# A decoder block on eight cores: the order of the loads ahead of a 24-step loop

## The edit

The loads ahead of the loop are put in another order. The moving rows of the second batch (`load_mov(1)`) and the stationary rows go ahead of the output weights; the gate and convolution weights that step 0 of the loop issued (`load_zr(3)`, `load_wx(7)`) are issued ahead of the loop; and the second broadcast (`load_eb(1)`) goes behind them and behind `load_wo(2)`. Beside this some pairs of semaphores are merged into one counter with two thresholds (`v` and `a_neg` into `dt_in`, `a_exp` and `ecs` into `exps`, `p_b` and `p_c` into `p_bc`, `p_mean` into `p_sum`, `fvar` and `fpow` into `xvar` and `xpow`); each wait is for the same event as before. Shown are the loads and one merged pair.

```diff
             load_eb(0)
             load_wx(X_RAW + 2)
+            load_mov(1)
+            load_sta(slice(BATCH, PAIRS), "sta_in2")
             load_wo(1)
-            load_sta(slice(BATCH, PAIRS), "sta_in2")
+            load_zr(Z_RAW)
+            load_wx(W_AHEAD + 2)
+            load_wo(2)
             load_eb(1)
-            load_wo(2)
-            load_mov(1)
             load_wo(3)
 
             for k in range(PAIRS):
-                if k + Z_RAW < PAIRS:
+                if k >= 1 and k + Z_RAW < PAIRS:
                     load_zr(k + Z_RAW)
-                if k + W_AHEAD + 2 < PAIRS:
+                if k >= 1 and k + W_AHEAD + 2 < PAIRS:
                     load_wx(k + W_AHEAD + 2)
...
-            act.wait_ge(s["v"], 1)
+            act.wait_ge(s["dt_in"], 2)
             act.activation(dt[:], v[:], ACT.Abs).then_inc(s["soft"], 1)
```

More of the change, by code:

```diff
@@ L112, in program @@
             "wo_in0 wo_in1 wo_in2 wo_in3 rows_out ec_out sta_in sta_in2 mov_in0 mov_in1 eb_in0 eb_in1 xw_in fw_in "
-            "y_out fill squared mean_sq pow xs x_tr x_hi x_lo aux_hi aux_lo a_exp a_neg p_dt p_b p_c bc_sb c_split "
-            "p_g g_sb v soft dt cum cum_hl ecs edge dd mask trig_d trig_a ctx_tr ctx_sb ctx_dup p_k krope_t krope_u "
+            "y_out fill squared mean_sq pow xs x_tr x_hi x_lo aux_hi aux_lo exps p_dt p_bc bc_sb c_split "
+            "p_g g_sb dt_in soft dt cum cum_hl edge dd mask trig_d trig_a ctx_tr ctx_sb ctx_dup p_k krope_t krope_u "
             "krope k_tr k_raw k_sb p_v v_sb wx_hi wx_lo p_x conv tap diff decay gd m zh_hi zh_lo p_z sz p_out p_in "
             "ce y sq ssq gate p_init p_xt xt p_sum two_x r1 ln ln_var x1 x1_tr x1_sb p_q rope_t rope_u rope q_tr "
-            "q_sb xb v2 kbd p_s mx sub ex p_pt pt p_av rec at p_at at_sb p_xo xr xln xvar raw_in wqc p_mean trig_q "
+            "q_sb xb v2 kbd p_s mx sub ex p_pt pt p_av rec at p_at at_sb p_xo xr xln xvar raw_in wqc trig_q "
             "reset_in pos_in xpow x2 x2_tr x2_hi x2_lo w_hi w_lo wd wd_hi wd_lo p_gu sg hid hid_hi hid_lo p_dn fr "
-            "fln fvar fpow xo").split()
+            "fln xo").split()
         s = {n: ctx.enter_context(nc.semaphore(n)) for n in names}
@@ L514, in initial @@
                 if k == 0:
-                    pe.wait_ge(s["v"], 1)
+                    pe.wait_ge(s["dt_in"], 2)
                     pe.wait_ge(s["c_split"], 2)
@@ L559, in _ @@
             pe.wait_ge(s["aux_lo"], 2)
-            for b, lo, done in ((bank[3], 0, "p_b"), (bank[4], N, "p_c")):
+            for b, lo in ((bank[3], 0), (bank[4], N)):
                 parts = []
@@ L563, in _ @@
                     parts += three(aux_hi[:, kt, lo:lo + N], aux_lo[:, kt, lo:lo + N], xh[:, kt], xl[:, kt])
-                products(b, parts).then_inc(s[done], 1)
+                products(b, parts).then_inc(s["p_bc"], 1)
             conv_in(0)
@@ L652, in _ @@
                 last = pe.matmul(bank[5][:, 0:D], less_mean[:], wq[:, kt], start=kt == 0, stop=kt == KT - 1)
-            last.then_inc(s["p_mean"], 1)
+            last.then_inc(s["p_sum"], 1)
             def r1_to_channels(t):
@@ L925, in _ @@
                 act.activation(xh[:, kt], bank[kt], ACT.Copy, scale=norm_c[:, kt:kt + 1]).then_inc(s["x_hi"], 1)
-            act.activation(a_neg[:], dtp[:, 1:2], ACT.Exp).then_inc(s["a_exp"], 1)
+            act.activation(a_neg[:], dtp[:, 1:2], ACT.Exp).then_inc(s["exps"], 1)
             round_wx(1)
             round_wx(2)
-            act.wait_ge(s["v"], 1)
+            act.wait_ge(s["dt_in"], 2)
             act.activation(dt[:], v[:], ACT.Abs).then_inc(s["soft"], 1)
@@ L935, in _ @@
             act.activation(dt[:], dt[:], ACT.Ln, bias=1.0).then_inc(s["soft"], 1)
-            act.wait_ge(s["p_b"], 1)
+            act.wait_ge(s["p_bc"], 1)
             act.activation(b_sb[:], bank[3], ACT.Copy).then_inc(s["bc_sb"], 1)
-            act.wait_ge(s["p_c"], 1)
+            act.wait_ge(s["p_bc"], 2)
             act.activation(c_sb[:], bank[4], ACT.Copy).then_inc(s["bc_sb"], 1)
@@ L944, in _ @@
             act.wait_ge(s["cum"], 1)
-            act.activation(ecs[:], cum[:], ACT.Exp).then_inc(s["ecs"], 1)
-            act.wait_ge(s["ecs"], 1)
+            act.activation(ecs[:], cum[:], ACT.Exp).then_inc(s["exps"], 1)
+            act.wait_ge(s["exps"], 2)
             for hf in range(2):
@@ L1164, in _ @@
                                          ).then_inc(s["x_lo"], 1)
-            dve.wait_ge(s["a_exp"], 1)
-            dve.tensor_scalar(a_neg[:], a_neg[:], -1.0, None, ALU.mult).then_inc(s["a_neg"], 1)
+            dve.wait_ge(s["exps"], 1)
+            dve.tensor_scalar(a_neg[:], a_neg[:], -1.0, None, ALU.mult).then_inc(s["dt_in"], 1)
             dve.wait_ge(s["p_dt"], 1)
-            dve.tensor_scalar(v[:], bank[2][:, 0:T // 2], dtp[:, 0:1], None, ALU.add).then_inc(s["v"], 1)
+            dve.tensor_scalar(v[:], bank[2][:, 0:T // 2], dtp[:, 0:1], None, ALU.add).then_inc(s["dt_in"], 1)
             dve.tensor_copy(sta[0:R_CONST], spread(raw_eye[:], 1, PAIRS)).then_inc(s["mask"], 1)
@@ L1175, in _ @@
             dve.wait_ge(s["dt"], 1)
-            dve.wait_ge(s["a_neg"], 1)
+            dve.wait_ge(s["dt_in"], 1)
             dve.tensor_scalar(dt[:], dt[:], a_neg[:], None, ALU.mult).then_inc(s["dt"], 1)
@@ L1311, in _ @@
             variance(r1[:, 0:1], st6[:, 0:1], mv[:, 0:1], rl[:, 0:1], 1, "ln", 0, "ln_var")
-            dve.wait_ge(s["p_mean"], 1)
+            dve.wait_ge(s["p_sum"], 2)
             for kt in range(KT):
@@ L1428, in final_statistics @@
                 dve.wait_ge(s["fr"], 1)
-                variance(r1[:, 0:2], st6[:, 0:2], mv[:, 0:2], rl[:, 0:2], 2, "fln", 0, "fvar")
+                variance(r1[:, 0:2], st6[:, 0:2], mv[:, 0:2], rl[:, 0:2], 2, "fln", 0, "xvar")
             def final_norm():
-                dve.wait_ge(s["fpow"], 1)
+                dve.wait_ge(s["xpow"], TILES + 1)
                 for t in range(2):
@@ L1439, in last_statistics @@
                 variance(down_banks[1][t - 2][:, 0:D].unsqueeze(1), st6[:, t:t + 1], mv[:, t:t + 1], rl[:, t:t + 1], 1,
-                         "fln", 2 * t, "fvar")
+                         "fln", 2 * t, "xvar")
             def last_norm(t):
-                dve.wait_ge(s["fpow"], t)
+                dve.wait_ge(s["xpow"], TILES + t)
                 dve.tensor_scalar(xo[:, t], down_banks[1][t - 2][:, 0:D], mv[:, t, 0:1], rl[:, t:t + 1], ALU.subtract, ALU.mult
@@ L1653, in _ @@
             for i, (lo, hi) in enumerate(((0, 2), (2, 3), (3, 4))):
-                pool.wait_ge(s["fvar"], i + 1)
-                root(rl[:, lo:hi], hi - lo, "fpow")
+                pool.wait_ge(s["xvar"], TILES + i + 1)
+                root(rl[:, lo:hi], hi - lo, "xpow")
 SCRATCH = {"cum_rows": (2, PAIRS, 2, 2, TILES, S), "ec_rows": (HEADS, T)}
```

## The program it belongs to

```python
z, xc, B, C, dt = split(rms(x) @ in_proj_w.T)          # 3072, 3072, 128, 128, 48 columns
xc = silu(causal_conv4(xc))                            # 48 heads x 64 channels
dt = softplus(dt + dt_bias); A = -exp(A_log)
# per head and token:
h = exp(A * dt_t) * h + B_t[:, None] * x_t[None, :]    # h starts from ssm_state
y_t = h . C_t + D * x_t
out = x + (rms(y) * inner_norm_w * silu(z)) @ out_proj_w.T
```

## Baseline

| what | value |
| --- | --- |
| device time, median of 3 runs | 270.62 us (269.21 to 273.29) |
| profiled execution, span of its slowest core (core 5) | 271.2 us |
| spans of cores 0 to 7 | 266.2, 268.1, 268.1, 266.7, 265.9, 271.2, 264.5, 269.4 us |
| PE busy | 248.9 us (92%) |
| DVE busy | 209.8 us (77%) |
| POOL busy | 178.0 us (66%) |
| ACT busy | 160.3 us (59%) |
| mean DMA rate over the span | 89 GB/s |
| one issue of `eb`, `zr_raw`, `wx_raw`, `wo_raw` | 256, 192, 128, 128 KB (`eb` has two to a load) |

### One profiled run, no edit

How to read it: one execution, slowest core, us unless ns; L and a number is a source line. 1 busy time by engine, 2 the same in 40 slices (tenths; PEclk the granted TensorE clock), 3 DMA queues, 4 the chain that set the end, 5 groups by cost and what they waited for, 6 DMA issues and landing times.

```text
span 271.2 us, 6173 instructions; the slowest of 8 cores (264.5 to 271.2 us)
## 1 busy us (share of the span) xinstructions
PE 248.9 (92%) x2289; PEld 204.1 (75%) x2289; DVE 209.8 (77%) x365; ACT 160.3 (59%) x318; POOL 178.0 (66%) x181
## 2 busy tenths in 40 slices
PE   0689896999999989999999999999988999999993
PEld 0678674788888868888888888877866787889992
DVE  0667986599989996988699988996499969556374
ACT  2367884855596449656955596434237788734330
POOL 2476994199999990999299949997346893400011
PEclk9999998999999999999999999999999989999999
DMA  5962598556554536243334322300000000000002
GB/s 136 221 154 50 125 136 179 164 154 195 161 167 106 168 118 180 79 137 115 105 94 121 109 73 85 94 22 0 1 2 0 2 2 2 4 0 4 0 0 77
DMA packets 22407, 24.02 MB, mean 89 GB/s; under 512 B 6962, under 2 KB 19606, under 8 KB 22378
## 3 DMA queue, kind: packets, MB, share of 16 engines
q1 hardware_dynamic: 20874, 22.29, 32.4%
q10 hardware_dynamic: 1504, 1.35, 2.0%
HBM read 22.80 MB, written 0.82 MB: 87 GB/s over the span
## 4 chain that ended last, share of the span: by engine, by line
PE 69%; DVE 15%; DMA 7%; SPq 3%; issue 3%; ACT 1%; POOL 1%; POOLq 0%; DVEq 0%
PE psum L418 31%; PE psum L529 13%; PE psum L508 4%; DMA dmv<-cum_rows 3%; PE psum L481 3%; PE psum L782 3%; PE psum L731 3%; DMA ident<-k_ident 3%; PE psum L767 2%; PE psum L754 2%; DVE acc L1209 2%; PE psum L800 2%; PE psum L427 1%; PE psum L464 1%; DVE raw_d L1235 1%
## 5 line engine op out<-in xcount | busy, mean ns | idle before, releaser
L1209 DVE SCALAR_TENSOR_TENSOR acc<-psum,par,acc 128x504 f32<-128x504 f32 (+2 forms) x72 | 52.8, 733 | 10.3 <-ACT acc L901 7.0
L529 PE MATMUL psum<-wo_raw,yz 128*128 128x256 f32 x192 | 47.2, 389 | 0.0
L529 PEld LDWEIGHTS psum<-wo_raw,yz 128*128 128x128 f32 x192 | 36.6, 194 | 5.5
L418 PE MATMUL psum<-xh,zh 128*128 128x512 f32 x96 | 38.2, 438 | 0.4 <-DVE yz L1259 0.3
L418 PE MATMUL psum<-xh,wx 128*128 128x512 f32 x96 | 35.9, 415 | 1.2 <-DVE acc L1213 1.2
L1480 POOL TENSOR_TENSOR wx<-wx_raw,wx 128x256 fp32r<-128x256 f32 x24 | 18.4, 769 | 27.3 <-ACT wx L879 27.2
L1504 POOL TENSOR_TENSOR e_sb<-e_sb,gd 128x512 f32<-128x512 f32 x24 | 33.1, 1379 | 1.8
L1476 POOL TENSOR_TENSOR rl<-rl,mhalf 128x1 f32<-128x1 f32 (+2 forms) x9 | 5.5, 615 | 41.1 <-DVE rl L1307 41.1
L1496 POOL TENSOR_TENSOR gd<-g_sb,dd 128x512 f32<-128x512 f32 x24 | 31.4, 1309 | 0.5
L1567 POOL TENSOR_TENSOR ssq<-ssq,sq 128x512 f32<-128x512 f32 x22 | 31.0, 1409 | 0.5 <-ACT sq L978 0.5
L982 ACT ACTIVATE psum<-psum 128x512 f32<-128x512 f32 x24 | 14.0, 582 | 22.0 <-PE psum L418 22.0
(11 more groups left out here) (199 smaller groups left out, 615.7 us busy)
## 6 DMA issues: line engine op xcount, KB each, us to landing
eb<-ec_rows SPq DMA_DIRECT2D x24, 256.0 KB, 4.2
zr_raw<-zr SPq DMA_DIRECT2D x24, 192.0 KB, 3.5
wx_raw<-wx SPq DMA_DIRECT2D x24, 128.0 KB, 3.7
wo_raw<-wo SPq DMA_DIRECT2D x24, 128.0 KB, 2.4
raw_d<-f_wd SPq DMA_DIRECT2D x3, 256.0 KB, 3.3
raw<-f_wg SPq DMA_DIRECT2D x2, 352.0 KB, 3.8
raw<-f_wu SPq DMA_DIRECT2D x2, 352.0 KB, 4.4
out<-xo SPq DMA_DIRECT2D x4, 128.0 KB, 1.7
```

What stands on the lines that cost most here:

```text
L418: last = pe.matmul(into, lhs, rhs, start=i == 0, stop=i == len(parts) - 1)
L529: last = pe.matmul(b_o[t // 2][:, t % 2 * D:(t % 2 + 1) * D], yz[:, k % 2, t * P:(t + 1) * P], wo_raw[:, k % O_RAW], start=k == 0 and t % ...
L1209: dve.scalar_tensor_tensor(a3[:, :, j:S], x3[:, :, 0:S - j], par[:, k, TAPS - 1 - j:TAPS - j], a3[:, :, j:S], ALU.mult, ALU.add).then_inc( ...
```

## Timing with the edit

Faster: a run takes 0.64% less time than it did.

The kernel with the change takes 269.91 us (median of 20 runs, 267.86 to 285.91), beside 271.97 us for the kernel before on the same chips. The ratio of the two is 0.9936 with a 95% interval of 0.9911 to 0.9961: faster by 0.6%, some 1.7 us, where 3.4 us were forecast. In some executions of any of these kernels cores of one die run at a lower granted clock and the time is some per cent longer; the ratios and the averages over runs leave those out.

A forecast was written before the change was run, and what follows sets the result against it. The loop was taken to run at TensorE's pace except for core 5's wait: 2.4 plus 1.6 us, 4.0 us, with some 0.7 us coming back. Taking 3.4 us off the 270.6 us median gave 267.2 us, range 264.8 to 270.2 us.

The forecast's parts named there:

- both waits would vanish: Core 5: TensorE's 2.4 us wait for the second batch's decay rows and ScalarE's 3.9 us for gate weights both go.
- they hang on what stands ahead in the queue: Decay rows land 8.69 us after issue because some 1.5 MB stands ahead; the new order puts about 0.9 MB less there.
- the projection behind the wait runs slow for want of clock: Core 5's output projection right behind TensorE's wait takes 3.31 us against 1.73 us for the next; 1.6 us to gain.
- the merged semaphores cost nothing: The merged semaphores wait for the same events as before and should cost nothing.
- the broadcast might land too late: Second broadcast, 512 KB, leaves some 3 us later; if landing after about 46 us, VectorE waits in the third step: 273 us.
- Taking 3.4 us off the 270.6 us median: Last step of the forecast: 3.4 us is taken off the 270.6 us median time, giving 267.2 us.
- The sum: Core 5: 2.4 us wait plus 1.6 us slow projection, 4.0 us; some 0.7 us comes back; 271.2 to about 268 us.
- another core with less to gain may then be the last: Once core 5 falls to about 268 us, another core may be slowest; core 6, at 264.5 us, is about the floor.

## Looking back

### Why the time fell by half of what was forecast

The main cause of the gain is one: a 512 KB broadcast, needed only in step 2 of the loop, stood on the queue ahead of two small loads that step 1 needs, the second batch's decay rows and the gate weights of step 3. Issued behind them it costs nothing that is seen. Shown from two sides: with the new order alone, and the old semaphores, the kernel took 0.9922 of the time before (0.9882 to 0.9962), and with nothing moved but that broadcast, to the end, 0.989 (0.9841 to 0.994). In the profiled executions of both every core passed the stretch from the first decay matmul to the second output projection in 20.6 to 21.2 us, where the kernel before took 20.6 to 25.6 us.

- **That both waits would vanish** was right for TensorE and half right for ScalarE. On core 5, for which it was worked out, TensorE's wait of 2.4 us for the decay rows is gone, as on all cores; it asks for them at 40.94 us, and when they landed isn't on record. ScalarE's wait of 3.9 us for gate weights became 1.6 us, off the path. The gate weights were put at about 38 us and landed at 41.6 us there (issued at 32.93 us, 8.7 us to landing), and at 39.5 us on core 6, just ahead of ScalarE's rounding at 39.76 us.
- **That they hang on what stands ahead in the queue** was right: with nothing moved but the broadcast behind them, no core waited for the decay rows. The Trainium skill, in "DMA: Bandwidth & Descriptors", section "Two DMAs through the same engine are not ordered", says that within one queue of one DMA engine the descriptors start in order. The traces agree, in that TensorE waited for the decay rows on all eight cores, 1.4 to 3.5 us, when 320 KB of weights more stood ahead of them, against six cores and 0.4 to 2.4 us in the kernel before. The time from issue to landing alone shows it less clearly: 7.0 to 10.1 us over the cores with the 320 KB, beside 8.69 us on core 5 of the kernel before.
- **That the projection behind the wait runs slow for want of clock** was right for core 5 (3.31 us against 1.73 us), and is seen again when only the gate weights go ahead (3.41 us). But in the kernel before only cores 2, 5 and 7 had a stretch at half the clock here (on core 7 behind the projection), and with the merged semaphores and the old order no core had one.
- **That the merged semaphores cost nothing** was right as far as it could be measured: alone they gave 0.9996 (0.9962 to 1.003), which leaves room for 1 us.
- **That the broadcast might land too late**, at 273 us, did not come: VectorE waited for it at most 0.5 us after the change. On core 5 it left at 34.34 us, 1.2 us later than before and not 3 us.
- **The step that failed is "Taking 3.4 us off the 270.6 us median".** The sum gave what core 5 would gain, 2.4 and 1.6 us less 0.7 us (which is 3.3 us, not 3.4), and for core 5 it held: its stretch fell from 23.9 to 20.7 us, by 3.2 us. It was then taken off the median time, as if the slowest core of every execution lost that much here. The runs show less. The average core lost 1.9 us in the profiled execution of the kernel before, which with 273.29 us was the slowest of its three runs, and 1.0 us in the one with the merged semaphores and the old order. In the runs of the kernel before that were compared with the order alone, the spans averaged 266.9 us over all cores and 269.1 us for the slowest; with the order alone these were 265.4 and 267.3 us, with the whole change, measured on another occasion, 265.8 and 267.9 us. So 1.1 to 1.5 us came off the average core and 1.2 to 1.8 us off the slowest.
- **Why the slowest core gives less than core 5's loss**: it isn't the last by this stretch alone. Cores 1 and 7 lost more than core 5 in it (24.0 and 25.6 us) and weren't the last. Core 5 was, since it also began the stretch latest, at 29.3 us, and took 68.5 us between its third and thirteenth output projection where core 0 took 67.1 us. The forecast said itself that "another core with less to gain may then be the last", and gave it no price; this should have been the larger part of the correction.
- **What sets the slowest core now** lies outside the stretch. The cores start their first matmul between 7.1 and 9.1 us, and in the profiled execution after the change cores 6 and 7 were granted 0.82 of the clock in two stretches, which cost core 6 4.2 us between the third and the thirteenth output projection. The change is neither shown to bring this nor cleared of it. Neither the order alone nor the broadcast moved to the end had such a stretch in its profile. But counted over every run, a core had a mean granted clock of 0.976 or less in 7 of 20 runs of the changed kernel, beside 3 of 46 of the kernel before, 1 of 12 with the order alone and none of 6 with the broadcast moved to the end; the 46 are not the runs that the 20 were measured beside, whose clocks aren't on record. What brings it stays open.

The two loads had to be moved together. The chain before named the decay rows, and the gate weights looked like a second symptom. With the decay rows alone ahead the time did not fall (1.0024, 0.9988 to 1.0059): on the slowest core ScalarE stood 2.7 us for the gate weights and handed that on to the decays and the scan. With the gate weights alone ahead it rose (1.0088, 1.0053 to 1.0124), since they and the convolution weights moved with them are 320 KB more ahead of the decay rows. The sum counted only the first wait; it came out for core 5 because the change moves both loads.

### What to carry to other kernels

On one queue a small load costs what stands ahead of it: order the loads by the time at which they are needed, and look first for the one large transfer with the latest use. When two loads of one step come late by nearly the same time, moving one alone may gain nothing, as the decay rows here, or lose, as the gate weights.

Where the metric is the slowest of several cores, size a gain by the average loss over the cores and over more than one execution, and ask what else makes the slowest core the last: here it lost more than the average at this place, and about as much again at each of two others.

### What the runs showed of the hardware

A wait of TensorE of 1.7 to 3.5 us in a busy stretch cost more than itself on nine of ten cores, two of the kernel before and seven of the kernel with the gate weights alone ahead: the granted clock was 0.50 (1.2 GHz) after it, and the projection behind it took 3.2 to 3.6 us of the timeline in place of 1.9 us. On the tenth, core 1 of the kernel before, the wait was 2.0 us and the next projection took the usual 1.9 us.

A granted clock of 0.82 for two stretches of some 15 us on two cores of one die, while the other two cores of that die kept 1.00, was not expected. The Trainium skill, in "TensorE: Matmul & The Clock Gate", "Part 1: The HAM clock gate (the "warmup" mystery)", names a limiter that takes a whole die to 13/16 of the clock; the level agrees with the 0.82, but the windows of this trace show it on cores 6 and 7 only.
